# Cross attention's preparation moved into the filling turns of its pipeline, and semaphores cleared by five engines

## The diff under test

Cross attention has no preparation block any more. Its work is cut into four portions, and each engine does a portion (`before(0)` to `before(3)`) ahead of turns -3, -2, -1 and 0. A portion holds the split of one quad of Wk and Wq, the products of Wv Wo of some heads, and the turning of one group of x and of the context (two groups in the third portion). The weights come from DRAM in four pieces of one quad each. Staging space is the experts' weight tile, which is loaded afterwards, once the last staged piece has been read. Layer norm's statistics are taken for group 0 first and then for the others, with Ln and Exp in place of Sqrt and a reciprocal. Independently of this, the semaphores at the end of the stages are cleared by five engines, a fifth each, instead of by SP alone. The new semaphores of `cross_block` are about as many as the ones of the removed block.

```diff
@@ -92,8 +92,28 @@
         with nc.Block() as block:
             @block.sync
             def _(sp):
-                for s in used:
+                for s in used[0::5]:
                     sp.sem_clear(s)
+            @block.scalar
+            def _(act):
+                for s in used[1::5]:
+                    act.sem_clear(s)
...
-def cross_prep_block(nc, sems, ins, c_view, x_all, xT_all, ctx_all, ctxT, gqk, Wq, Wk, WvWo, ident):
...
-def cross_block(nc, sems, x_all, xT_all, ctx_all, ctxT, gqk, Wq, Wk, WvWo, ident, moments, rstd, prefetch, prefetched):
+def cross_block(nc, sems, ins, c_view, x_all, xT_all, ctx_all, ctxT, gqk, Wq, Wk, WvWo, ident, moments, rstd, staging,
+                prefetch, prefetched):
...
+        gq_gk = sb("gq_gk", [P, 2])
+        HALF = (1 + KH) * G
+        raw_qk = [staging[:, n * HALF:(n + 1) * HALF] for n in range(2)]
+        raw_vo = [sb(f"raw_vo{n}", [P, QH * CDIM + QH * HID]) for n in range(2)]
+        xn = staging[:, 2 * HALF:2 * HALF + NP * HID].rearrange("p (q c) -> p q c", q=NP)
...
-        def run_units(body, eng):
+        def run_units(body, eng, before):
+            before(0)
             body(-3, -3, live=1)
+            before(1)
             body(-2, -2, live=2)
+            before(2)
             body(-1, -1, live=3)
+            before(3)
...
+            def load_qk(quad):
+                sp.dma_start(raw_qk[quad % 2], ins["xWkq"][quad]).then_inc(qk_in[quad % 2], 16)
+            def load_vo(quad):
+                sp.dma_start(raw_vo[quad % 2][:], ins["xWvo"][quad]).then_inc(vo_in[quad % 2], 16)
+            sp.dma_start(ctx_all[:, 0:NP, :], c_view[:, 0:NP, :]).then_inc(ctx_in[0], 16)
+            load_qk(0)
+            sp.dma_start(gq_gk[:], ins["gq_gk"]).then_inc(gains_in, 16)
+            load_qk(1)
+            sp.dma_start(ctx_all[:, NP:PAIRS, :], c_view[:, NP:PAIRS, :]).then_inc(ctx_in[1], 16)
+            load_vo(0)
+            load_vo(1)
+            sp.wait_ge(qk_low, 1)
+            load_qk(2)
+            sp.wait_ge(qk_low, 2)
+            load_qk(3)
+            sp.wait_ge(product_x, 2)
+            load_vo(2)
+            sp.wait_ge(product_x, 4)
+            load_vo(3)
+            sp.wait_ge(qk_low, QUADS)
+            sp.wait_ge(xT_x, GROUPS)
             for dst, src in prefetch:
...
+            def low_parts(quad):
+                pool.wait_ge(qk_high, 2 * quad + 1)
+                pool.tensor_tensor(Wk_low[:, quad, :], raw_qk[quad % 2][:, 0:G], Wk_high[:, quad, :], ALU.subtract)\
+                    .then_inc(Wk_low_s, 1)
+                pool.wait_ge(qk_high, 2 * quad + 2)
+                pool.wait_ge(Wk_low_s, quad + 1)
+                pool.tensor_tensor(Wq_low[:, :, quad, :], raw_qk[quad % 2][:, G:HALF].rearrange("p (k c) -> p k c", k=KH),
+                                   Wq_high[:, :, quad, :], ALU.subtract).then_inc(qk_low, 1)
+            def before(step):
+                low_parts(step)
+                if step == 0:
+                    pool.wait_ge(consts_set, CONSTS)
+                    pool.wait_ge(xT_kept, KH)
+                    pool.wait_ge(ctx_kept, 1)
+                    split_pair(0, 0)
+                    pool.wait_ge(ctx_in[0], 16)
+                    keep_ctx(0, 0)
+                if step == 3:
+                    pool.wait_ge(xT_kept, KH * GROUPS)
+                    pool.wait_ge(ctx_kept, GROUPS)
+                    pool.wait_ge(ctx_in[1], 16)
+            run_units(body, pool, before)
...
+            def turn_ctx(g):
+                pe.wait_ge(ctx_in[min(g, 1)], 16)
+                for p in range(NP):
+                    last = pe.transpose(pc(bank5, p), ctx_all[:, g * NP + p, :], ident)
+                last.then_inc(ctx_x, 1)
+            def turn_x(g):
+                pe.wait_ge(xn_s, g + 1)
+                for kk, bank in enumerate((bank6, bank1)):
+                    for p in range(NP):
+                        last = pe.transpose(pc(bank, p), xn[:, p, kk * P:(kk + 1) * P], ident)
+                last.then_inc(xT_x, 1)
+            def products(quad, half, bank):
+                pe.wait_ge(vo_in[quad % 2], 16 * (quad // 2 + 1))
+                for n in range(2):
+                    h = 2 * half + n
+                    last = pe.matmul(bank[:, n * HID:(n + 1) * HID], raw_vo[quad % 2][:, h * CDIM:(h + 1) * CDIM],
+                                     raw_vo[quad % 2][:, QH * CDIM + h * HID:QH * CDIM + (h + 1) * HID], start=True, stop=True)
+                last.then_inc(product_x, 1)
+            def before(step):
+                if step == 0:
+                    turn_ctx(0)
+                    turn_x(0)
+                if step == 1:
+                    pe.wait_ge(ctx_kept, 1)
+                    turn_ctx(1)
+                    pe.wait_ge(xT_kept, KH)
+                    turn_x(1)
+                    pe.wait_ge(ctx_kept, 2)
+                    products(0, 0, bank5)
+                    pe.wait_ge(xT_kept, 2 * KH)
+                    products(0, 1, bank6)
+                if step == 2:
+                    pe.wait_ge(product_low, 1)
+                    turn_ctx(2)
+                    pe.wait_ge(product_low, 2)
+                    turn_x(2)
+                    pe.wait_ge(ctx_kept, 3)
+                    products(1, 0, bank5)
+                    pe.wait_ge(xT_kept, 3 * KH)
+                    products(1, 1, bank6)
+                    pe.wait_ge(product_low, 3)
+                    turn_ctx(3)
+                    pe.wait_ge(product_low, 4)
+                    turn_x(3)
+                    pe.wait_ge(xT_kept, 4 * KH)
+                if step == 3:
+                    pe.wait_ge(ctx_kept, 4)
+                    products(2, 0, bank5)
+                    products(2, 1, bank6)
+                    pe.wait_ge(S["pc_late_low_s"], done(0))
+                    products(3, 0, bank1)
+                    pe.wait_ge(product_low, 5)
+                    products(3, 1, bank5)
+                    pe.wait_ge(product_low, 2 * QUADS)
+                pe.wait_ge(qk_low, step + 1)
...
+            def deviation(pairs_of, n):
+                act.wait_ge(ln_moments, n)
+                act.activation(lnv[:, pairs_of], moments[:, pairs_of, 1], ACT.Ln, bias=eps[:]).then_inc(ln_log, 1)
+                act.wait_ge(ln_log, n)
+                act.activation(rstd[:, pairs_of], lnv[:, pairs_of], ACT.Exp, scale=-0.5).then_inc(ln_rstd, 1)
+            def keep_ctxT(g):
+                act.wait_ge(ctx_x, g + 1)
+                act.copy(ctxT[:, g * G:(g + 1) * G], bank5[:]).then_inc(ctx_kept, 1)
+            def keep_xT(g):
+                act.wait_ge(xT_x, g + 1)
+                for kk, bank in enumerate((bank6, bank1)):
+                    act.copy(xT_all[:, kk, g * G:(g + 1) * G], bank[:]).then_inc(xT_kept, 1)
+            def high_parts(quad):
+                act.wait_ge(qk_in[quad % 2], 16 * (quad // 2 + 1))
+                act.copy(Wk_high[:, quad, :], raw_qk[quad % 2][:, 0:G]).then_inc(qk_high, 1)
+                act.copy(Wq_high[:, :, quad, :], raw_qk[quad % 2][:, G:HALF].rearrange("p (k c) -> p k c", k=KH))\
+                    .then_inc(qk_high, 1)
+            def product_high_part(quad, half, bank):
+                n = 2 * quad + half
+                act.wait_ge(product_x, n + 1)
+                act.copy(WvWo_high[:, n * G:(n + 1) * G], bank[:]).then_inc(product_high, 1)
+            def before(step):
+                if step == 0:
+                    keep_ctxT(0)
+                    deviation(slice(0, NP), 1)
+                    high_parts(0)
+                    keep_xT(0)
+                    deviation(slice(NP, PAIRS), 2)
+                if step == 1:
+                    act.wait_ge(gains_done, 1)
+                    high_parts(1)
+                    keep_ctxT(1)
+                    keep_xT(1)
+                    product_high_part(0, 0, bank5)
+                    product_high_part(0, 1, bank6)
+                if step == 2:
+                    high_parts(2)
+                    keep_ctxT(2)
+                    keep_xT(2)
+                    product_high_part(1, 0, bank5)
+                    product_high_part(1, 1, bank6)
+                    keep_ctxT(3)
+                    keep_xT(3)
+                if step == 3:
+                    high_parts(3)
+                    product_high_part(2, 0, bank5)
+                    product_high_part(2, 1, bank6)
+                    product_high_part(3, 0, bank1)
+                    product_high_part(3, 1, bank5)
...
+            def statistics(first, last_one, n):
+                for p in range(first, last_one):
+                    dve.bn_stats(stats_all[:, p, :], x_all[:, p, :]).then_inc(ln_stats, 1)
+                for p in range(first, last_one):
+                    dve.wait_ge(ln_stats, p + 1)
+                    last = dve.bn_aggr(moments[:, p, :], stats_all[:, p, :])
+                last.then_inc(ln_moments, 1)
+            def normalise(g):
+                dve.wait_ge(ln_rstd, min(g, 1) + 1)
```

(97 more changed lines are left out.)

## The computation

```python
def _L0_xattn_ref(hidden_states, encoder_hidden_states, Wq, Wk, Wv, Wo, gq, gk):   # H = 16, D = 128
    q = (hidden_states @ Wq).reshape(B, Sq, H, D)
    k = (encoder_hidden_states @ Wk).reshape(B, Skv, H, D)
    v = (encoder_hidden_states @ Wv).reshape(B, Skv, H, D)
    q = rmsnorm(q, gq)
    k = rmsnorm(k, gk)
    scores = jnp.einsum('bqhd,bkhd->bhqk', q, k) * scale
    attn = jax.nn.softmax(scores, axis=-1)
    out = jnp.einsum('bhqk,bkhd->bqhd', attn, v)
    return out.reshape(B, Sq, H * D) @ Wo
...
    x = x + _L0_xattn_ref(_layernorm(x, axis=-1), ctx_1024, ...)
```

## Where the time went without the edit

| what | before |
|---|---|
| time, median of 3 runs | 1687.03 us (1684.32 to 1688.88) |
| time of the profiled execution | 1686.59 us |
| its span | 1684.8 us |
| busy in the span: PE, DVE, ACT, POOL | 93%, 81%, 73%, 43% |
| mean granted TensorE clock | 0.965 of full speed |

### Its profile

The page is one execution under the profiler, slowest core; times in us unless marked ns, Lnnn a source line. Parts: engine busy times, 40 slices in busy tenths (PEclk is TensorE's granted clock), DMA queues, the critical chain, the costliest instruction groups (busy, mean ns, idle before and its releaser), DMA issues. The chain is left out here.

```text
span 1684.8 us, 39516 instructions
## 1 busy us (share of the span) xinstructions
PE 1573.7 (93%) x13863; PEld 1289.2 (77%) x13867; DVE 1372.9 (81%) x2432; ACT 1224.8 (73%) x3987; POOL 716.6 (43%) x1078
## 2 busy tenths in 40 slices
PE   6789999999999999999999998279999999997997
PEld 3568888878888878888888886258888888886786
DVE  4769999989999999999999996436776776775776
ACT  2569999989999989999999996156666666664210
POOL 3246666666666666666666664131101011110210
PEclk8899999999999999999999999579999999999899
DMA  4001111111101111111101110320000000000000
GB/s 144 32 19 46 47 47 47 36 43 47 47 32 47 47 47 32 47 47 47 48 32 47 47 47 1 128 98 2 1 0 0 0 0 0 0 0 1 13 19 19
DMA packets 16235, 59.31 MB, mean 35 GB/s; under 512 B 2104, under 2 KB 6336, under 8 KB 15168
## 3 DMA queue, kind: packets, MB, share of 16 engines
q1 hardware_dynamic: 16192, 58.76, 10.4%
HBM read 56.66 MB, written 2.10 MB: 35 GB/s over the span
## 5 line engine op out<-in xcount | busy, mean ns | idle before, releaser
L480 PE MATMUL bank<-x_high,w_high 128*128 (+1 forms) x512 | 228.0, 445 | 11.4 <-POOL w_low L325 11.1
L480 PE MATMUL bank<-x_high,w_low 128*128 (+1 forms) x512 | 204.1, 399 | 0.0
L480 PE MATMUL bank<-x_low,w_high 128*128 (+1 forms) x512 | 203.2, 397 | 0.0
L325 POOL TENSOR_TENSOR w_low<-head_weights,w_high 128x1024 fp32r<-128x1024 f32 x64 | 153.5, 2398 | 5.1
L847 DVE SCALAR_TENSOR_TENSOR k_chan<-bank,head_weights,k_chan 128x504 f32<-128x504 f32 (+2 forms) x192 | 139.9, 729 | 3.9 <-ACT k_chan L676 1.6
L335 POOL CAST o_high<-o_chan 128x512 fp32r<-128x512 f32 x64 | 39.1, 612 | 243.7 <-DVE o_chan L881 243.7
L847 DVE SCALAR_TENSOR_TENSOR w_chan<-bank,head_weights,w_chan 128x504 f32<-128x504 f32 (+2 forms) x192 | 139.2, 725 | 4.1 <-ACT w_chan L676 4.1
L847 DVE SCALAR_TENSOR_TENSOR q_chan<-bank,head_weights,q_chan 128x504 f32<-128x504 f32 (+2 forms) x192 | 139.3, 725 | 2.1 <-ACT q_chan L676 1.9
L847 DVE SCALAR_TENSOR_TENSOR v_chan<-bank,head_weights,v_chan 128x504 f32<-128x504 f32 (+2 forms) x192 | 138.3, 720 | 0.1
L480 PEld LDWEIGHTS bank<-x_high,w_high 128*128 128x128 f32 x512 | 98.5, 192 | 27.1 <-issue 13.4
L480 PEld LDWEIGHTS bank<-x_high,w_low 128*128 128x128 f32 x512 | 97.8, 191 | 23.2
(11 more groups left out here) (249 smaller groups left out, 5397.3 us busy)
## 6 DMA issues: line engine op xcount, KB each, us to landing
head_weights<-in_w_heads SPq DMA_DIRECT2D x64, 648.5 KB, 3.9
x_all<-in_x SPq DMA_DIRECT2D x4, 512.0 KB, 8.6
Wo<-in_Wo SPq DMA_DIRECT2D x1, 2048.0 KB, 11.3
prep_raw<-in_xWq SPq DMA_DIRECT2D x2, 1024.0 KB, 6.9
prep_Wo<-in_xWo SPq DMA_DIRECT2D x2, 1024.0 KB, 9.7
experts<-in_experts SPq DMA_DIRECT2D x1, 2048.0 KB
out<-x_all SPq DMA_DIRECT2D x16, 128.0 KB, 1.7
prep_raw<-in_xWk SPq DMA_DIRECT2D x1, 1024.0 KB, 8.6
```

What stands on the lines that cost most here:

```text
L325: pool.tensor_tensor(w_low[par][:], hw[par][:, 0:W_F2], w_high[par][:], ALU.subtract).then_inc(S["w_low_s"], 1)
L480: last = pe.matmul(bank[:], weights[par][:, cols], inputs[:, turn, kk, :], start=(kk + i == 0), stop=(kk == KH - 1 and i == 2))
```

## Measured

Change in run time: -0.64%.

| what | before | after |
|---|---|---|
| time, median of 7 runs | 1687.03 us (1681.99 to 1689.37) | 1675.63 us (1672.37 to 1679.66) |
| ratio to before | | 0.9936, 95% interval 0.9925 to 0.9947 |
| time of the profiled execution | 1686.59 us | 1672.37 us |
| its span | 1684.8 us | 1670.6 us |
| mean granted TensorE clock | 0.965 | 0.972 |

The kernel is 11.4 us faster by the medians. The profiled execution of after is the fastest of its seven, so the spans differ by more, 14.2 us. Slot attention, which nothing was changed in, ends 2.06 us earlier in that trace. Over the eight traces of this study its end lies between 1061.6 and 1064.6 us whatever the kernel, so those 2 us are not put down to the change.

A forecast was written before the change was run, and what follows sets the result against it. At the handover the prediction saw a chain of waits, with no engine setting the pace. From 1687.0 us it took 7 us for clearing and 6.4 us for the earlier turn 0, giving 1673.6 us, range 1664 to 1681.

The forecast's parts named there:

- The clearing: Handover to cross attention and tail behind the last store: five engines clearing semaphores save 3.5 us twice, 7 us in all.
- The first projection: Start of cross attention: needing only a quarter of the context, it comes 14 us after the first transfer instead of 41.4.
- The pauses between the filling turns: Turns -3 to 0 of cross attention: three portions between them, each awaiting GpSimd's split, add 7 us each, 21 us.
- Turn 0 6.4 us earlier: From cross attention's first transfer to turn 0: 14 + 20 + 21 = 55 us instead of 61.4 us.
- The steady turns are the same: Cross attention's turns after the filling: claimed unchanged, with no time gained or lost in the sum.
- the filling was put 3 us too long: First transfer of cross attention to turn 0: forecast at 14 + 20 + 21 = 55 us.

## Review

### Why the prediction was right, and where it was not

The main cause of the outcome is the clearing of semaphores. With the five-engine clearing alone the kernel took 1680.15 us, 7.1 us less than the 1687.28 us of the kernel before beside it; the whole change brought 11.4 us. The moved preparation alone brought 1.9 us (0.9982 to 1.0002 of the time before, so no gain is certain); on top of the faster clearing it is worth 4.5 us by the medians (1680.15 to 1675.63), and there the ratios are apart, 0.9956 to 0.9979 of the time before without it and 0.9925 to 0.9947 with it. The two separate effects add up to 9.0 us by the medians; the 2.4 us to the whole are not explained. Each of the three ratios is uncertain by about 0.1%, some 1.8 us, and the filling turns varied by 4.3 us between two executions of one kernel.

*The clearing (7 us forecast: 5 us in each of two places cut to about a fifth, counted as 3.5 us saved twice).* Right in sum, in part by luck. With every semaphore cleared twice the handover took 6.6 us more and the tail 6.0 us, so the estimate of 5 us for clearing in each place was low; five engines save 4.2 and 3.0 us, less than four fifths, so the two errors cancel.

*The first projection (14 us after the first transfer instead of 41.4).* Right: 12.5 us in the changed kernel's trace.

*The pauses between the filling turns (7 us each).* Right in sum: the turns grew by 4.0, 8.6 and 6.9 us, 19.5 us for 21. The path was only half seen. The forecast let each turn start when GpSimd has split its quad; but in the changed kernel's trace the split for turn -1 had ended 4.0 us before that turn (1102.34 and 1106.32), which was released by ScalarE's copy of the turned x, and turn 0 by VectorE's low part of the last product, 1.25 us behind its split. The splits work from further up the chain: beside them VectorE's four normalisations took 4.50 us instead of 1.38 us, as the forecast had it, and the low parts and turnings behind them came later.

*Turn 0 6.4 us earlier.* Nearly: 9.5 us in that trace, but 5.4 us in a trace of the moved preparation with SyncE's clearing whose execution took about the median time, and whose clock was 0.65 to 0.85 in the turns.

*The steady turns are the same.* This step failed; the forecast gave it no price. In the changed kernel's trace 4.5 us come back behind turn 0, although the instructions are the same, and in all three places TensorE runs at the lower of its two levels, 1.2 GHz (a granted clock of 0.50), for some 3 us.

- 1.4 us behind turn 0 (29.4 us to the first pair's sum at a mean clock of 0.95, where 28.0 us at 1.00 stood before). Here the cause is shown. TensorE waits 1.4 and 1.8 us in the last portion and comes to turn 0 at 0.50. With 18 useless products put into the waits of the portions the clock was 1.00 and the stretch took 28.0 us again, beside the same transfer. The whole kernel then took 0.9918 of the time before, against 0.9936; the intervals overlap.
- 1.5 us in the last turns of cross attention (5.70 us at a mean clock of 0.70 for the same 33 matmul records that took 4.19 us at 1.00). In all eight traces TensorE has just waited 2.3 us for VectorE there. In six the clock then falls, and it doesn't in the kernel before and in the one with five-engine clearing alone. One of the six is the old preparation with every semaphore cleared twice. So the interleaving isn't what does it, and whether the moved preparation has a part in it is not shown.
- 1.6 us at the start of the experts. These stand in all four traces with interleaving (105.2 to 105.3 us) and in none of the other four (103.7 us). The rows below show how they come about: in the changed kernel the clock rises earlier ahead of the first expert's sum, TensorE is done with its products sooner, and waits 2.50 us for VectorE's gates, where it waited 1.08 us before. The stretch ends no earlier for it, at 19.0 us in both. Behind the longer wait the clock is 0.50 again, and the first products take 5.64 us instead of 4.06 us. This is read from the rows; no run was made that shortens the wait, and why the clock rises earlier was not tried.

First before, then after:

```profile
1573.56 0.60 PE L1941 MATMUL e_small<-cst,e_gates 128*8 128x128 f32 x4 [1.08 <-DVE e_gates L2087]
```

```profile
1573.56:1577.62 4.06, 3.53 (x16) 2.44 (x16) 3.79 (x10) 0.57 (x1) 0.00 (x0) 1.00 0.00 0
```

```profile
1560.75 0.60 PE L2038 MATMUL e_small<-cst,e_gates 128*8 128x128 f32 x4 [2.50 <-DVE e_gates L2184]
```

```profile
1560.75:1566.39 5.64, 5.11 (x17) 3.58 (x17) 4.87 (x12) 0.58 (x1) 0.00 (x0) 0.70 0.00 0
```

With all portions ahead of the turns, turn 0 comes 5.4 us later than in the changed kernel, the loss behind it is 3.0 us less, and the time is the same, 1676.21 us. The interleaving with the turns has therefore not paid. What is left beside the clearing is that turn 0 came 57.4 us behind the first transfer even so, where it took 59.8 to 61.4 us with the old preparation: loads and splits by quarters, the group order and the missing block's end did that together, and none of them was run alone.

So the forecast of 1673.6 us came out 2 us from the measured 1675.63 us, in part by luck, with errors that partly offset each other: the filling was put 3 us too long by the changed kernel's trace, and the return of 4.5 us behind it was not seen.

What stays open: why the same wait in the last turns of cross attention lets the clock fall in six traces and not in two, why it rises earlier ahead of the experts, where the five engines lose 2.8 us of the clearing's share, and the 2.4 us by which the whole exceeds its two parts.

### What to carry to other kernels

Count the semaphores between two stages and behind the last store: a serial clear of 91 and 109 was 6.0 and 6.6 us here, it shows in no row as busy, and dividing it among idle engines saved 7.2 us. When work is spread into the waits of a pipeline's start, look at TensorE's granted clock in the stretch behind it: waits of 1.4 and 1.8 us just ahead of the dense part cost 1.4 us there. Look in short windows: a mean clock of 1.00 over 393 us hid a loss of 1.5 us. The filling, in which TensorE was busy for 28.9 of 51.65 us, took 55.96 us in another execution of the same kernel, at a lower clock, so one trace of such a stage, above all of the fastest run, is not the median.

### What the hardware showed that was not expected

A semaphore's clear by SyncE costs 60 to 65 ns, by doubling 109 and 91 of them. Five engines side by side brought 7.2 us of the 10.0 us that a fifth each would have.

Adding TensorE work made a stretch faster: 18 constant products in waits took the clock behind them from 0.95 to 1.00 and 29.4 us to 28.0 us. The Trainium skill, page "TensorE: Matmul & The Clock Gate", section "Part 1: The HAM clock gate (the "warmup" mystery)", says that the gate is set by how busy the engine has recently been; these two traces agree.

A wait of 2.3 us ahead of the same matmuls was followed by a granted clock of 0.50 in six traces and of 1.00 in two, and the matmuls' stretch took 5.6 to 5.7 us in the six and 4.19 us in the two.

VectorE's four normalisations took 1.38 us alone and 4.50 us beside GpSimd's splits. The timelines of both engines in the changed kernel:

```profile
1071.99 1.38 DVE L1827 TENSOR_SCALAR experts<-x_all,moments,rstd 128x256 f32<-128x256 f32 x4 [2.17 <-ACT rstd L1695]
...
1098.32 4.50 DVE L1827 TENSOR_SCALAR experts<-x_all,moments,rstd 128x256 f32<-128x256 f32 x4
```

```profile
1098.53 1.31 POOL L1508 TENSOR_TENSOR Wk_low<-experts,Wk_high 128x512 fp32r<-128x512 f32 x1 [8.72 <-ACT Wk_high L1708]
1099.98 2.36 POOL L1512 TENSOR_TENSOR Wq_low<-experts,Wq_high 128x1024 fp32r<-128x1024 f32 x1
```

The Trainium skill, page "SBUF — State Buffer", section "SBUF: two separate sides", calls the port pair that these two engines share an exclusive lock, held for a whole instruction; it names VectorE operations in a mode that uses both ports, and no row shows the mode of these. The row of 4.50 us, which ends 0.5 us behind the second split, agrees; one of its four operations took 2.58 us, where each takes 0.41 us in the row of 1.38 us.
